# A graph network on one core: later turns of last rows and carries in the convolutions, and sorts with one open accumulation and keys split by 392

**Profiler page.** How to read it: one execution, slowest core, us unless ns; L and a number is a source line. 1 busy time by engine, 2 the same in 40 slices (tenths; PEclk the granted TensorE clock), 3 DMA queues, 4 the chain that set the end, 5 groups by cost and what they waited for, 6 DMA issues and landing times. The chain is left out here.

```text
span 13303.5 us, 108614 instructions
## 1 busy us (share of the span) xinstructions
PE 5451.7 (41%) x22477; PEld 3436.5 (26%) x22477; DVE 8102.6 (61%) x18576; ACT 2476.1 (19%) x4959; POOL 8068.7 (61%) x8239
## 2 busy tenths in 40 slices
PE   8999982269788778877200000000000000001200
PEld 3434441257444465557100000000000000000200
DVE  8996662245556526667767667676676676654245
ACT  1212222212111122223211111111111111100200
POOL 0006776765566417760567667676676776677776
PEclk9999885555888769998555555555555555555555
DMA  2001113333210151106322222222222222333233
GB/s 84 0 4 34 40 39 60 73 85 88 33 21 21 30 123 24 25 23 163 69 50 51 49 50 51 49 51 50 49 51 50 48 52 64 73 99 79 70 82 92
DMA packets 954143, 748.82 MB, mean 56 GB/s; under 512 B 703186, under 2 KB 727250, under 8 KB 953818
## 3 DMA queue, kind: packets, MB, share of 16 engines
q1 hardware_dynamic: 686778, 487.81, 13.2%
q0 software_dynamic: 263424, 259.03, 11.9%
q10 hardware_dynamic: 3744, 0.19, 0.0%
HBM read 417.79 MB, written 328.58 MB: 56 GB/s over the span
## 5 line engine op out<-in xcount | busy, mean ns | idle before, releaser
L306 POOL DMA_INDIRECT round_g<-h_tab,round_ix x3920 | 3700.7, 944 | 1891.8 <-issue 1705.0
L2184 PE MATMUL round_pC<-round_sc,round_A 128*128 128x64 f32 x560 | 184.5, 426 | 4849.5 <-DVE round_sc L2276 4849.5
L1888 PE MATMUL conv_pU<-spl,conv_zT 128*128 128x320 f32 (+2 forms) x4704 | 1643.3, 481 | 9.6 <-DVE conv_cmb L2007 9.6
L2184 PEld LDWEIGHTS round_pC<-round_sc,round_A 128*128 128x128 f32 x560 | 140.0, 310 | 4894.1 <-issue 4894.1
L2273 DVE TENSOR_TENSOR round_msg<-round_g,round_pW 128x896 f32<-128x896 f32 x280 | 471.2, 1683 | 1063.3 <-DMA round_g<-h_tab,round_ix 1063.3
L306 POOL DMA_INDIRECT m_hb<-in_x,m_dst x392 | 381.7, 974 | 1159.1 <-DMA m_hb<-in_ea 1049.9
L1845 POOL DMA_INDIRECT mx_n<-conv_rows,conv_nx x784 | 783.0, 999 | 404.2 <-issue 217.3
L1888 PEld LDWEIGHTS conv_pU<-spl,conv_zT 128*128 128x128 f32 (+2 forms) x4704 | 875.5, 207 | 440.5 <-issue 266.9
L2007 DVE TENSOR_TENSOR conv_cmb<-conv_pU,conv_co 128x320 f32<-128x320 f32 x784 | 379.8, 484 | 810.6 <-PE conv_pU L1888 810.6
L1236 DVE TENSOR_TENSOR_SCAN sum_sO<-sum_fl,sum_sO,sum_sT 64x896 f32<-64x896 f32 x110 | 228.3, 2076 | 863.5 <-ACT sum_sT L1162 863.5
L1931 ACT ACTIVATE conv_zT<-conv_pZ 128x256 f32<-128x256 f32 x784 | 301.3, 384 | 1883.7 <-PE conv_pZ L1878 1883.5
(11 more groups left out here) (332 smaller groups left out, 15694.2 us busy)
## 6 DMA issues: line engine op xcount, KB each, us to landing
h_tab<-round_rows SPq DMA_DIRECT2D x280, 448.0 KB, 2.6
round_g<-h_tab,round_ix POOLq DMA_INDIRECT x3920
mx_n<-bysrc_empty SPq DMA_DIRECT2D x56, 448.0 KB, 5.3
sum_fl<-same_s SPq DMA_DIRECT2D x112, 224.0 KB, 3.6
sum_s<-sum_rows SPq DMA_DIRECT2D x112, 224.0 KB, 2.4
n_conv_ga<-mx_n SPq DMA_DIRECT2D x56, 448.0 KB, 4.1
sum_g<-r_rows SPq DMA_DIRECT2D x56, 231.0 KB
x_rows<-n_net_o SPq DMA_DIRECT2D x28, 455.0 KB, 3.4
```

Of the source, the lines that this page charges most:

```text
L306: pool.indirect_dma_start(out=dst[:, t, :], out_offset=None, in_=table, in_offset=bass.IndirectOffsetOnAxis(ap=idx[:, t:t + 1], axis=0)).t ...
L1888: x = t_.matmul(pU[par].rearrange("p j o -> p (j o)"), zT[par][0:w, k, :], splw[0:w, k, :], start=(k == 0), stop=(k == 2))
L2184: x = t_.matmul(pC[:, u, 0:D], Am[:, k, :], by_t(sc[u])[:, TR - 1, :], start=True, stop=(k == 0))
```

**Timings so far.**

| what | value |
|---|---|
| median of 3 runs | 13316.64 us (13311.74 to 13325.03) |
| profiled execution | 13305.32 us, span 13303.5 us |
| VectorE (DVE) busy | 8102.6 us (61%) |
| GpSimd (POOL) busy | 8068.7 us (61%) |
| TensorE (PE) busy | 5451.7 us (41%) |
| ScalarE (ACT) busy | 2476.1 us (19%) |

**Task.**

```python
def _spline_conv(x, src, dst, pseudo, W, root, bias, num_nodes):
    basis, wi = _spline_basis(pseudo)            # 4 of 25 kernels per edge
    xW = jnp.einsum('ni,kio->nko', x, W)
    gathered = xW[src[:, None], wi]
    msg = jnp.einsum('es,eso->eo', basis, gathered)
    agg = jax.ops.segment_max(msg, dst, num_segments=num_nodes)
    agg = jnp.where(jnp.isneginf(agg), 0.0, agg)
    return agg + x @ root + bias
...
x = _layernorm(x + L0(x, edge_index, edge_attr_64, ...))   # message MLP, mean by src
x = _layernorm(x + L1(x, edge_index, edge_attr_2, ...))    # two spline convolutions
x = _layernorm(x + L2(x, edge_weight, ...))                # ten sparse rounds
x = _layernorm(x + L3(x, edge_index))                      # degree-normalised sum
```

**Change tried.**

`LO`, the size of the low digit, goes from 512 to 392, and so `HI`, the number of high digits, from 98 to 128. The high digit is now a multiplication by 1/392, rounded to an integer, and a repair of digits that came out one off. The sort loop no longer puts the table into PSUM anew for each group: it is put there once, and the groups are added to the open accumulation. In the convolutions PE turns the last rows of the block before at step 5 instead of 3, and the carry at step 2 of the block after that instead of step 5; VectorE's `run_across` moves from step 4 to 5 and `join` from step 6 to step 3 of the next block. The last block's carries follow the loop.

```diff
--- before.py
+++ after.py
@@ -21,7 +21,7 @@
 TR = 14
 TN = 2 * T
 CO = NP // P
-LO = 512
+LO = 392
 HI = NP // LO
 RS = NP + 1
 ZROW = NP
@@ -338,7 +338,7 @@
                 tab = cs("tab", [HI, 2, LO])
                 hiT = cs("hiT", [HI, 2, G, P])
                 keyB = cs("keyB", [P, 2, G, P])
-                junk = cs("junk", [P, 2, 2 * G, LO])
+                junk = cs("junk", [P, 2, 2 * G, G * P])
                 rank = cs("rank", [P, 2, UN])
                 pC = ps(f"{name}_pC", [HI, LO], F32, c)
                 pL = [ps(f"{name}_pL{k}", [P, LO], F32, c) for k in range(2)]
@@ -443,11 +443,19 @@
                             o.did(v.memset(empty[0][:, :, :], 0.0))
                         dve.wait_ge(s_key, 16)
                         o.did(v.tensor_copy(key_f[:, :], key_i[:, :]))
-                        o.did(v.tensor_scalar(dig_i[:, :], key_i[:, :], 9, None, ALU.arith_shift_right))
+                        o.done()
+                        o.did(v.tensor_scalar(dig_i[:, :], key_f[:, :], 1.0 / LO, None, ALU.mult))
                         o.done()
                         o.did(v.tensor_copy(hi_f[:, :], dig_i[:, :]))
                         o.did(v.scalar_tensor_tensor(out=lo_f[:, :], in0=dig_i[:, :], scalar=-float(LO), in1=key_f[:, :],
                                                      op0=ALU.mult, op1=ALU.add))
+                        for step, test, edge in ((-1.0, ALU.is_lt, 0.0), (1.0, ALU.is_ge, float(LO))):
+                            o.done()
+                            o.did(v.tensor_scalar(junk[:, 0, 0, 0:CO], lo_f[:, :], edge, step, test, ALU.mult))
+                            o.done()
+                            o.did(v.tensor_tensor(hi_f[:, :], hi_f[:, :], junk[:, 0, 0, 0:CO], ALU.add))
+                            o.did(v.scalar_tensor_tensor(out=lo_f[:, :], in0=junk[:, 0, 0, 0:CO], scalar=-float(LO), in1=lo_f[:, :],
+                                                         op0=ALU.mult, op1=ALU.add))
                         o.restart()
                         dve.sem_inc(s_dig, 1)
 
@@ -481,9 +489,9 @@
 
                         o.did(v.tensor_scalar(last_t[:, :], ends[:, :], -1.0 - ZROW, None, ALU.add))
                         o.done()
-                        o.did(v.tensor_scalar(junk[0:HI, 0, 0, :], hist[:, :], 0.5, None, ALU.is_gt))
+                        o.did(v.tensor_scalar(junk[0:HI, 0, 0, 0:LO], hist[:, :], 0.5, None, ALU.is_gt))
                         o.done()
-                        o.did(v.tensor_tensor(last_t[:, :], last_t[:, :], junk[0:HI, 0, 0, :], ALU.mult))
+                        o.did(v.tensor_tensor(last_t[:, :], last_t[:, :], junk[0:HI, 0, 0, 0:LO], ALU.mult))
                         o.done()
                         o.did(v.tensor_scalar(last_t[:, :], last_t[:, :], float(ZROW), None, ALU.add))
                         o.done()
@@ -507,7 +515,7 @@
                                                        op0=ALU.is_equal, op1=ALU.mult,
                                                        accum_out=rank[:, 0, j:j + 1]).then_inc(s_eq, 1)
                                 dve.wait_ge(s_look, n + 1)
-                                v.scalar_tensor_tensor(out=junk[:, 1, p * G + k, :], in0=pL[j % 2][:, :], scalar=1.0,
+                                v.scalar_tensor_tensor(out=junk[:, 1, p * G + k, 0:LO], in0=pL[j % 2][:, :], scalar=1.0,
                                                        in1=oh_lo[:, p * G + k, :], op0=ALU.mult, op1=ALU.mult,
                                                        accum_out=rank[:, 1, j:j + 1]).then_inc(s_rank, 1)
 
@@ -602,6 +610,7 @@
                         pe.wait_ge(s_row, 1)
                         t.matmul(pB[0:HI, 0:1], above[0:HI, 0:HI], ends[:, LO - 1:LO], start=True, stop=True).then_inc(s_base, 1)
                         pe.wait_ge(s_st, 1)
+                        t.matmul(pC[:, :], ident[0:HI, 0:HI], tab[:, 0, :], start=True, stop=False, skip_group_check=True)
 
                         def message_columns(i, q):
                             u, t0, nt = spread_of(q)
@@ -640,10 +649,9 @@
                                 x.then_inc(s_T, 1)
 
                                 ge(pe, s_tab, g)
-                                t.matmul(pC[:, :], ident[0:HI, 0:HI], tab[:, p, :], start=True, stop=False)
                                 for k in range(GROUPS[q]):
                                     x = t.matmul(pC[:, :], oh_hi[:, p * G + k, :], oh_lo[:, p * G + k, :],
-                                                 start=False, stop=(k == GROUPS[q] - 1))
+                                                 start=False, stop=False, skip_group_check=True)
                                 x.then_inc(s_upd, 1)
                                 pe.wait_ge(s_hT, g + 1)
                                 for k in range(GROUPS[q]):
@@ -1910,12 +1918,13 @@
                                         kernelmul(i, u, t - 1)
                                     elif not first:
                                         kernelmul(*before_b(i, u), T - 1)
-                                    if t == 3 and not first:
+                                    if t == 2 and not (isinstance(i, int) and i == 0):
+                                        turn_carry(i - 1, u)
+                                    if t == 5 and not first:
                                         turn_lasts(*before_b(i, u))
-                                    if t == 5 and not first:
-                                        turn_carry(*before_b(i, u))
                         steps(pe, step, H)
                         kernelmul(H - 1, 1, T - 1)
+                        turn_carry(H - 1, 0)
                         turn_lasts(H - 1, 1)
                         turn_carry(H - 1, 1)
 
@@ -2027,10 +2036,10 @@
                                 if not first:
                                     if t == 1:
                                         run_inside(*before_b(i, u))
-                                    if t == 4:
+                                    if t == 3 and not (isinstance(i, int) and i == 0):
+                                        join(i - 1, u)
+                                    if t == 5:
                                         run_across(*before_b(i, u))
-                                    if t == 6:
-                                        join(*before_b(i, u))
                             sum_up(i, u, T - 1)
                         dve.wait_ge(s_co1, 16)
                         for k in range(KS):
@@ -2047,6 +2056,7 @@
                             dve.wait_ge(s_z, (KS + 1) * NB)
                             dve.sem_inc(s_q, 1)
                         block_of(H - 1, 1, None)
+                        join(H - 1, 0)
                         run_inside(H - 1, 1)
                         run_across(H - 1, 1)
                         join(H - 1, 1)
```

**Forecast.** Different engines bound each stage: VectorE the sort by source, POOL the sort by destination, PE conv1, POOL's floor conv2. Savings 85 + 18 - 5 + 140 + 45 = 283 us of 13316.6 gave 13033 us, between 12950 and 13130.

**Effect.** The kernel now needs 2.9% less time.

The changed kernel takes 12936.42 us (median of 4 runs, 12935.2 to 12937.44) against 13318.72 us before (4 runs): a ratio of 0.9713, 95% interval 0.9696 to 0.973, or 382 us less. The profiled execution took 12936.61 us with a span of 12934.8 us. The prediction was 13033 us with a range from 12950; the time lies 14 us under the range.

What follows compares the result with a forecast made beforehand.

Steps and rivals of the forecast that it cites:

- the first convolution: Conv1 block falls from 22.1 us to about 19.6, with PE busy 19.0 us per block: 2.5 us times 56, 140 us.
- The second convolution: Conv2 block falls from 18.8 us only to POOL's floor of 17.9 us: 0.8 us times 56, 45 us.
- The sorts: Both sorts together save 98 us: 85 in the sort by source, 18 in the histograms, less 5 for digit repairs.
- the sort by source: Its loop saves 3 us per 14-column step, 2.1 of it from shorter VectorE work, over 28 steps: 85 us.
- The two histograms: Histograms of both sorts save about 0.023 us in each of 784 columns, 18 us.
- the digit repairs: Repairs of the high digit in the sorts cost 5 us.
- The loop by destination: Sort by destination gains nothing in its loop; POOL's 235 indirect transfers, 1.277 us each, fill the 300 us window.
- The feared loss: Late join holds POOL's queue; 112 blocks grow 1.5 us each, 168 us, giving 13387 us; chance of slower 0.03.

**Why the prediction was right in direction and too small.**

**The main cause of the measured gain, and where the size failed.** The kernel went from 13318.7 to 12936.4 us, 382 us less, and 236 us of it lie in the first convolution, from 1273.1 to 1036.8 us. The prediction gave that stage 140 us, and this is the term that was mis-sized. It took PE's work per block, 19.0 us at a granted clock of 0.87, as fixed and set the new block at 19.6 us. But the 0.87 came from the very wait that the change removes. In each block PE stood 2.43 us until VectorE had the carry, and behind that stand, in three blocks of four, TensorE ran for some microseconds at its half clock (1.2 instead of 2.4 GHz): six matmuls took up to 3.7 instead of 1.98 us. With the carry turned a block later the clock is 0.97, the same work takes PE 17.0 us, and the block goes down to 18.1 us, where POOL with its 14 indirect transfers of 1.29 us each is full. So a block lost 4.0 us and not 2.5.

**The shown cause.** Filling that stand in the kernel before with three spare matmuls, with nothing moved, brought 13308.6 to 13121.4 us and the clock to 1.00, with blocks of 19.5 us each. That is 142 us in the first and 43 us in the second convolution from the clock, as the stand was filled and not shortened. The rest of the first convolution's gain, some 95 us, fits the stand itself going, from 19.5 to POOL's 18.1 us per block, but no run has that part alone. Undoing only the carry's new place in the changed kernel cost 137 us, 150 by the marks of the first convolution, with its clock down to 0.90. Undoing only the place of the last rows cost nothing (12935.3 us). The Trainium skill, "TensorE: Matmul & The Clock Gate", section "A second HAM failure mode: psum-queue depth-cycling", tells of a kernel in which PE idled so often for short moments between groups of matmuls that its clock swung between the two levels; the trace agrees that short idle moments can do this, with stands of 1.9 to 2.4 us once per block.

**The clock was in view.** The row of the first convolution showed 0.87 and that of the second 0.95, both below full speed on an engine that was busy 86 and 81% of the time. The prediction carried this into the new block unchanged. The timeline of that stage before already had a block of 19.5 us and matmuls of double length in another, right behind the carry. Reading what stood ahead of the slow ones would have led to POOL's floor for the first convolution too, 22.1 - 17.9 = 4.2 us per block, or 235 us. That this is so near the 236 measured is in part luck: the blocks lost 4.0 us each, 224 in all, and the rest lies outside the steady blocks. Even with the clock left out, the 19.6 us was loose: 22.1 less both stands, 2.43 and 0.64, is 19.0.

**The second convolution.** Forecast 45 us, from 18.8 us per block down to POOL's floor because both stands go; measured 52.7. The floor was right. What kept the blocks above it was less the stands than the half clock behind them in about every second block, 19.65 instead of 18.0 us: with the stand ahead of the carry filled, and the one of 1.23 us ahead of the last rows left in place, the blocks take 18.0 us each and 43 us are gained. So the near hit in size is in part luck.

**The sorts.** Forecast 98 us; measured 102.7, which is a sum of misses that nearly cancel. In the sort by source VectorE's product over 392 instead of 512 elements took 0.56 instead of 0.69 us (the prediction wrote 0.12 us for the saving, where its own 0.0012 us per element would give 0.14), and a step 20.6 instead of 23.3 us, 2.7 where 3 were forecast, so the loop gave 76 and not 85 us. The two histograms with the digit repairs gave 16 us where 13 were forecast (12.3 and 6.1 us, less the loop's first step, which lies in the 12.3); the repairs cost 2.9 us of VectorE in each sort, 5.8 where 5 were forecast. The loop by destination was to gain nothing because POOL is full in it; it is, with 236 transfers in 300 us after the change and 235 before, yet the stage lost 11.4 us, 7 of them before its first ranks were written (from 38.0 to 30.9 us behind the histogram's copy).

**The feared loss.** The way to a slower kernel was that a late join holds back POOL, which takes its transfers in the order written, and so makes fetches late. Fetches do come late now, and VectorE waits 102.7 us for them in the first convolution, but this is POOL running full and not POOL waiting: it waits 14.9 us there for rows from the join, in a window of 960 us, against 128.8 us before in one of 1200.

**What to carry to other kernels.**

A granted clock below 1 in a stage is a cost that a change may remove, so find what stands ahead of the slow matmuls before taking PE's busy time as fixed; when the wait goes, take the busy time at the full clock and look for the next engine's floor. A short wait of PE for a small result of another engine, once per block, can be worth a block of delay in the order of PE's instructions if the buffers allow it. Filling such a stand with spare matmuls is a quick test of what it costs, and here it gave about half of the gain by itself.

**What the runs showed of the hardware.**

A stand of 1.9 to 2.4 us once per 20 us block brought TensorE to its half clock for some microseconds, on an engine that was busy 86% of the time. Shorter ones can do it too: in the changed kernel, with one stand of 0.4 to 1.8 us per block of the first convolution, the half clock followed in five blocks of 56, behind stands of 1.5 to 1.6 us, and the clock of the stage was 0.97. Not every stand did it: most others of 1.5 us there had the full clock behind them. In the kernel before, one block in four kept the full clock behind the same 2.43 us, in a pattern that repeats every four blocks. With two stands of 0.63 us per block, or of 0.76 and 1.23 us in the second convolution, the clock stayed at 1.00, and so it did in the first convolution with the last rows turned early, where two blocks of three had a stand of 0.4 to 0.9 and one of 1.2 to 1.6 us. What decides between them stays open.

The same step of three transposes and one product takes 2.29 us in the first convolution and 1.95 us in the second, at full clock in both. PE's timeline of the second convolution in the kernel before:

```profile
5321.04 0.49 PE L1878 MATMUL conv_pZ<-ident,conv_z 128*128 128x128 f32 x3
5321.37 1.78 PE L1888 MATMUL conv_pU<-spl,conv_zT 128*128 128x320 f32 x6
5322.99 0.49 PE L1878 MATMUL conv_pZ<-ident,conv_z 128*128 128x128 f32 x3
```

The products take 1.78 us where the first convolution has 1.98. The last slice of the product has 64 rows in the first and 65 in the second. In the first, PE's weight loads stood 0.44 us ahead of the 64-row loads and again behind them, with no releaser in the trace:

```profile
3933.67 0.29 PEld L1888 LDWEIGHTS conv_pU<-spl,conv_zT 64*128 64x128 f32 x2 [0.44 <-issue]
3934.40 0.28 PEld L1878 LDWEIGHTS conv_pZ<-ident,conv_z 128*128 128x128 f32 x3 [0.44 <-issue]
```

No run changed the 65th row alone, so whether it is the cause is not shown.
